# DLRM tower on one core: blocks of two tiles, nine one-hot tables, paired row transposes, 26x26 products

### Which function is being tuned?

```python
e = jnp.stack([tbl_0[ids[:, 0]], ..., tbl_25[ids[:, 25]]], axis=1)      # 2048 x 26 x 128
sd = jnp.einsum('bfd,bd->bf', e, dense)                                 # 26
ss = jnp.einsum('bfd,bgd->bfg', e, e)
iu, ju = jnp.triu_indices(26, k=1)
z = jnp.concatenate([dense, sd, ss[:, iu, ju]], axis=1)                 # 128 + 351
h = jnp.concatenate([z, dense], axis=1)                                 # 607
h = jnp.maximum(h @ W_top1 + b_top1, 0.0)                               # 607 x 512
h = jnp.maximum(h @ W_top2 + b_top2, 0.0)                               # 512 x 256
return h @ W_top3                                                       # 256 x 1
```

### Which lines change?

Blocks have two tiles instead of four, so that the one-hot multiplications have 256 columns. The one-hot tables are 6 in the first block, 8 in the second and 9 in the other six; the eighth and the ninth are tables of 1250 rows (24 and 6), in ten chunks of 125. Two tables make one unit and share a PSUM bank; one compare fills up to four chunks. The compare reads int32 ids from SBUF and row numbers from PSUM. The groups of the network are seven of two tiles and two of one. With 64 or 32 rows in a tile group, one transpose in `rows` takes two or four features. The products are 26x26 (vectors 1 to 26 against 0 to 25). Half of the copies of `rows` go to ScalarE. The ring of gathered rows has 8 slots instead of 10. The second dense part of `W_top1` and some tables are loaded later, into rooms that others leave.

```diff
-BLOCK = 4
-E_RING = 10
+BLOCK = 2
+WIDE = BLOCK * P
+E_RING = 8
-HOT_RING = 4
+HOT_RING = 3
+HOT_WIDE = 4
+ID_RING = 3
-HOT_TABLES = [7, 7, 7, 7]
-GROUPS = [4, 4, 4, 2, 2]
+HOT = [0, 7, 8, 10, 15, 22, 23, 24, 6]
+HOT_TABLES = [6, 8, 9, 9, 9, 9, 9, 9]
+GROUPS = [2, 2, 2, 2, 2, 2, 2, 1, 1]
...
             def pick(s):
...
-                pe.wait_ge(hot_made, s + 1)
-                nc.tensor.matmul(pick_ps[u % 2][:, :], tab_hi[0:KR, i, c, :], hots[0:KR, s % HOT_RING, :],
+                if k == 0:
+                    pe.wait_ge(hot_made, a + 1)
+                out = pick_ps[u % 2][:, half * WIDE:(half + 1) * WIDE]
+                nc.tensor.matmul(out, tab_hi[0:KR, chunk_at[i] + c, :], hots[0:KR, a % HOT_RING, k, :],
                                  start=(c == 0), stop=False)
-                nc.tensor.matmul(pick_ps[u % 2][:, :], tab_lo[0:KR, i, c, :], hots[0:KR, s % HOT_RING, :],
-                                 start=False, stop=(c == KC - 1)).then_inc(hot_used, 1)
+                mm = nc.tensor.matmul(out, tab_lo[0:KR, chunk_at[i] + c, :], hots[0:KR, a % HOT_RING, k, :],
+                                      start=False, stop=(c == chunks[i] - 1))
+                if k == w - 1:
+                    mm.then_inc(hot_used, 1)
...
-                        mm = nc.tensor.matmul(gram_ps[h][QUAD * j:QUAD * (j + 1), q * V:(q + 1) * V],
-                                              flat[:, s * V:s * V + QUAD], flat[:, s * V:(s + 1) * V],
+                        mm = nc.tensor.matmul(gram_ps[h][QUAD * j:QUAD * j + C, q * C:(q + 1) * C],
+                                              flat[:, s * V + 1:(s + 1) * V], flat[:, s * V:s * V + C],
                                               start=True, stop=True)
...
             def rows(g, fill):
...
-                for i, f in enumerate(fill):
-                    mm = nc.tensor.transpose(mlp_ps[b][0:w, i * P:(i + 1) * P],
-                                             gram[:, f, 0:GROUPS[g], :].rearrange("p k q -> p (k q)"), ident[:, :])
+                for i, f in enumerate(fill[::per]):
+                    n = min(per, fill[-1] + 1 - f)
+                    mm = nc.tensor.transpose(mlp_ps[b][0:n * w, i * P:(i + 1) * P],
+                                             gram[:, f * w:(f + n) * w], ident[:, :])
...
-                nc.vector.tensor_scalar(hots[0:KR, s % HOT_RING, :], (id_rows[:, u % 2, :] if u < FIRST else ids_ps[:, :])[0:KR, :], row_of[0:KR, c:c + 1], None,
-                                        ALU.is_equal).then_inc(hot_made, 1)
+                nc.vector.tensor_tensor(
+                    hots[0:KR, a % HOT_RING, 0:w, :],
+                    id_rows[0:KR, u % ID_RING, at:at + WIDE].unsqueeze(1).to_broadcast([KR, w, WIDE]),
+                    row_of[0:KR, row:row + w].unsqueeze(2).to_broadcast([KR, w, WIDE]),
+                    ALU.is_equal).then_inc(hot_made, 1)
...
-                    gram[:, :, k, QUAD // 2 * h:QUAD // 2 * (h + 1)].rearrange("p g q -> p q g"),
-                    gram_ps[h][:, 0:QUAD // 2 * V].rearrange("p (q g) -> p q g", g=V)[:, :, 0:V - 1],
+                    gram_of(g)[:, :, k, QUAD // 2 * h:QUAD // 2 * (h + 1)],
+                    gram_ps[h][:, 0:QUAD // 2 * C].rearrange("p (q f) -> p f q", f=C),
...
-                    op = nc.scalar.copy(slot[:, :, pos:pos + n].rearrange("p s v -> p v s"),
-                                        turn_ps[:, i * P:(i + n) * P].rearrange("p (v s) -> p v s", v=n))
+                    op = nc.scalar.copy(slot[:, :, pos:pos + n],
+                                        turn_ps[:, i * P:(i + n) * P].rearrange("p (v s) -> p s v", v=n))
```

More of the change, by code:

```diff
@@ L68, in dlrm_kernel @@
     V = F + 1
-    PAIRS = V * (V - 1) // 2
+    C = V - 1
+    PAIRS = V * C // 2
     N1, N2 = w2.shape
@@ L74, in dlrm_kernel @@
     assert PC * CH == PAIRS and PC <= P and sum(GROUPS) == TILES and B == P * TILES
[L76 to L79, removed]
+    NH = len(HOT)
     BLOCKS = TILES // BLOCK
-    assert len(hot) >= NH == HOT_TABLES[0] and len(HOT_TABLES) == BLOCKS
-    units = [(n, i) for n in range(BLOCKS) for i in range(HOT_TABLES[n])]
-    units_to = [sum(HOT_TABLES[:n]) for n in range(BLOCKS + 1)]
-    UNITS = len(units)
-    FIRST = units_to[1]
+    assert len(HOT_TABLES) == BLOCKS and max(HOT_TABLES) == NH
+    chunks = [tables[f].shape[0] // KR for f in HOT]
+    assert all(tables[f].shape[0] == KR * n for f, n in zip(HOT, chunks))
+    chunk_at = [sum(chunks[:i]) for i in range(NH + 1)]
+    kinds = sorted(set(chunks))
+    row_at = {n: sum(kinds[:k]) for k, n in enumerate(kinds)}
+    slot_of = [sorted(HOT).index(f) for f in HOT]
+    units = [(n, range(i, min(i + 2, HOT_TABLES[n]))) for n in range(BLOCKS) for i in range(0, HOT_TABLES[n], 2)]
+    UNITS = len(units)
+    units_to = [sum(m < n for m, _ in units) for n in range(BLOCKS + 1)]
+    hot_groups, steps = [], []
+    for u, (n, pair) in enumerate(units):
+        for half, i in enumerate(pair):
+            for c in range(0, chunks[i], HOT_WIDE):
+                w = min(HOT_WIDE, chunks[i] - c)
+                steps += [(len(hot_groups), k) for k in range(w)]
+                hot_groups.append((u, half, i, c, w))
+    STEPS, HOTS = len(steps), len(hot_groups)
+    hots_to = [sum(x[0] < u for x in hot_groups) for u in range(UNITS + 1)]
+    steps_to = [sum(chunks[i] for _, pair in units[:u] for i in pair) for u in range(UNITS + 1)]
+    first_use = {}
+    for a, (u, half, i, c, w) in enumerate(hot_groups):
+        first_use.setdefault(i, a)
     members = []
     for t in range(TILES):
-        arrive = [0] + [f + 1 for f in range(F) if f not in hot[:HOT_TABLES[t // BLOCK]]]
+        arrive = [0] + [f + 1 for f in range(F) if f not in HOT[:HOT_TABLES[t // BLOCK]]]
         members.append([arrive[g:g + GATHER_GROUP] for g in range(0, len(arrive), GATHER_GROUP)])
@@ L98, in dlrm_kernel @@
     XW = P * V
-    PAD = QUAD - V
-    first_pair = [g * (V - 1) - g * (g - 1) // 2 for g in range(V)]
+    first_pair = [g * C - g * (g - 1) // 2 for g in range(V)]
     g_first = [sum(GROUPS[:g]) for g in range(len(GROUPS))]
@@ L107, in dlrm_kernel, with steps_after @@
     group_of = [g for g, w in enumerate(GROUPS) for _ in range(w)]
[L110 to L116, removed]
+    BURSTS = 4
+    AHEAD = 1
+    def steps_after(t, i):
+        n, k = divmod(t * BURSTS + i + 1 + AHEAD, BLOCK * BURSTS)
+        here, then = steps_to[units_to[min(n + 1, BLOCKS)]], steps_to[units_to[min(n + 2, BLOCKS)]]
+        return here + (then - here) * k // (BLOCK * BURSTS)
     def mixed(picks, others):
@@ L123, in mixed @@
         return out if others else list(picks)
-    BURSTS = 4
-    TURN_AFTER = [0, 1, 1, 2, 3]
-    FILLS = [range(r, min(r + J, V - 1)) for r in range(0, V - 1, J)]
+    TURN_AFTER = [0, 1, 1, 2, 3, 3]
+    ROWS_FILL = 8
+    FILLS = [range(r, min(r + ROWS_FILL, C)) for r in range(0, C, ROWS_FILL)]
     rows_of = lambda g: [("rows", g, r) for r in FILLS]
+    rows_on_dve = lambda fill: (FILLS.index(fill) - len(FILLS)) % 2 == 1
     pairs_of = lambda g: [("pairs", g, c) for c in range(CH)]
@@ L138, in dlrm_kernel @@
     late = {part: [] for part in ("layer1", "layer2", "layer3")}
+    for i in range(HOT_TABLES[1], NH):
+        after[0, 1 + 2 * (i - HOT_TABLES[1])] += [("table", i, 0)]
+    after[2, 0] += [("w1_add", 0, 0)]
     for g, e in enumerate(g_last[:-1]):
-        after[e + 1, 0] += rows_of(g)[:4]
-        after[e + 1, 1] += rows_of(g)[4:]
+        after[e + 1, 0] += rows_of(g)[:2]
+        after[e + 1, 1] += rows_of(g)[2:]
         after[e + 1, 2] += pairs_of(g)[:1]
@@ L173, in at_first @@
         out = []
-        for s in range(steps_before(0)):
+        n = steps_after(0, -1)
+        table_after = {chunk_at[i] - 3 * HOT_WIDE: i for i in range(2, HOT_TABLES[1])}
+        assert max(table_after) < n
+        for s in range(n):
             out.append(("pick", 0, s))
+            out += [("table", table_after[s], 0)] if s in table_after else []
             out += [("turn", 0, g) for g in range(len(members[0]))
-                    if s + 1 == steps_before(0) * (4 * len(members[0]) + 6 * (g + 1)) // (10 * len(members[0]))]
+                    if s + 1 == n * (4 * len(members[0]) + 6 * (g + 1)) // (10 * len(members[0]))]
         return out
-    def at_start_of(t):
-        return before[t] + [("turn", t, g) for g in range(len(members[t]) if TILES - ALONE <= t < TILES else 0)]
     use_at = {}
@@ L199, in dlrm_kernel @@
         ids_sb = sb("ids_sb", [P, TILES * F], I32)
-        row_of_i = sb("row_of_i", [P, KC], I32)
-        row_of = sb("row_of", [P, KC])
+        row_of_i = sb("row_of_i", [P, sum(kinds)], I32)
         rows_in = sb("rows_in", [P, E_RING, GATHER_GROUP, D])
[L203 to L209, removed]
+        vecs = sb("vecs", [P, X_SLOTS, XW])
+        tab_hi = sb("tab_hi", [P, chunk_at[NH], D], F32R)
+        tab_lo = sb("tab_lo", [P, chunk_at[NH], D], F32R)
+        id_rows = sb("id_rows", [P, ID_RING, 2 * WIDE], I32)
```

(162 more changed lines are left out.)

112 lines of the change are left out of this document (53 added, 59 removed).

### What did one profiled run look like?

How to read it: one execution, slowest core, us unless ns; L and a number is a source line. 1 busy time by engine, 2 the same in 40 slices (tenths; PEclk the granted TensorE clock), 3 DMA queues, 4 the chain that set the end, 5 groups by cost and what they waited for, 6 DMA issues and landing times.

```text
span 435.5 us, 12100 instructions
## 1 busy us (share of the span) xinstructions
PE 350.0 (80%) x5358; PEld 251.8 (58%) x5358; DVE 201.2 (46%) x412; ACT 179.7 (41%) x321; POOL 297.8 (68%) x311
## 2 busy tenths in 40 slices
PE   1898674777658697798978997997978697998997
PEld 1676553555546574555647874554647554577776
DVE  3996564453527664355443684455423210031320
ACT  3464452442525353354435263455414533533112
POOL 6887777777777777777777777777777777770000
PEclk9999898595959989899997799899988898996999
DMA  7869322332323332224223232232222222220000
GB/s 217 225 166 253 106 87 79 81 81 59 102 54 86 86 75 60 80 76 87 62 72 84 76 89 73 65 85 52 60 56 61 53 56 56 50 56 15 2 2 1
DMA packets 19759, 34.67 MB, mean 80 GB/s; under 512 B 7090, under 2 KB 9778, under 8 KB 19708
## 3 DMA queue, kind: packets, MB, share of 16 engines
q0 software_dynamic: 9728, 19.94, 17.6%
q1 hardware_dynamic: 9980, 13.97, 12.0%
HBM read 33.88 MB, written 0.01 MB: 78 GB/s over the span
## 4 chain that ended last, share of the span: by engine, by line
POOL 58%; issue 19%; PE 15%; DMA 4%; ACT 2%; DVE 1%; POOLq 0%
POOL rows_in L358 58%; DMA rows_in<-tbl,ids_sb 4%; PE mlp_ps L464 3%; PE mlp_ps L453 3%; PE turn_ps L380 2%; PE gram_ps L411 1%; PE mlp_ps L449 1%; PE mlp_ps L424 1%; PE mlp_ps L475 1%; PE mlp_ps L435 1%; ACT vecs L643 1%; ACT vecs L631 1%; PE pick_ps L396 1%; PE pick_ps L394 1%; DMA ids_sb<-ids 1%
## 5 line engine op out<-in xcount | busy, mean ns | idle before, releaser
L358 POOL DMA_INDIRECT rows_in<-tbl,ids_sb x304 | 297.0, 977 | 94.4 <-issue 91.2
L523 DVE TENSOR_SCALAR hots<-ids_ps,row_of 125x512 fp32r<-125x512 f32 x168 | 119.1, 745 | 135.3 <-PE pick_ps L396 90.8
L631 ACT COPY vecs<-turn_ps 128x128 f32<-128x128 f32 (+3 forms) x128 | 95.7, 838 | 112.4 <-PE turn_ps L380 112.4
L394 PE MATMUL pick_ps<-hots,tab_hi 125*128 125x512 f32 x224 | 109.2, 487 | 10.8 <-DVE hots L523 10.8
L380 PE MATMUL turn_ps<-ident,rows_in 128*128 128x128 f32 x320 | 57.3, 306 | 55.2 <-DMA rows_in<-tbl,ids_sb 52.8
L396 PE MATMUL pick_ps<-hots,tab_lo 125*128 125x512 f32 x224 | 95.6, 427 | 0.0
L380 PEld LDWEIGHTS turn_ps<-ident,rows_in 128*128 128x128 f32 x320 | 37.3, 151 | 65.8 <-DMA rows_in<-tbl,ids_sb 59.9
L411 PEld LDWEIGHTS gram_ps<-vecs 128*32 128x32 f32 x4096 | 47.4, 114 | 38.9 <-ACT vecs L631 18.9
L411 PE MATMUL gram_ps<-vecs 128*32 128x27 f32 x4096 | 56.0, 200 | 14.3 <-ACT vecs L631 9.4
L394 PEld LDWEIGHTS pick_ps<-hots,tab_hi 125*128 125x128 f32 x224 | 47.3, 211 | 22.7 <-issue 11.8
L396 PEld LDWEIGHTS pick_ps<-hots,tab_lo 125*128 125x128 f32 x224 | 47.5, 212 | 9.2 <-issue 2.9
(11 more groups left out here) (29 smaller groups left out, 136.9 us busy)
## 6 DMA issues: line engine op xcount, KB each, us to landing
id_rows<-id_columns SPq DMA_DIRECT2D x28, 256.0 KB
rows_in<-tbl,ids_sb POOLq DMA_INDIRECT x304, 2.5
h<-tbl SPq DMA_DIRECT2D x3, 448.0 KB
gram<-tbl SPq DMA_DIRECT2D x3, 448.0 KB
rows_in<-dense SPq DMA_DIRECT2D x16, 64.0 KB, 3.4
w_pairs<-W_top SPq DMA_DIRECT2D x3, 234.0 KB
w_dense<-W_top SPq DMA_DIRECT2D x2, 256.0 KB
w_sb<-W_top SPq DMA_DIRECT2D x1, 512.0 KB
```

The source lines that it names most:

```text
L358: nc.gpsimd.indirect_dma_start(rows_in[:, k % E_RING, i, :], None, tables[f], bass.IndirectOffsetOnAxis(ap=ids_sb[:, t * F + f:t * F + f + ...
L394: nc.tensor.matmul(pick_ps[u % 2][:, :], tab_hi[0:KR, i, c, :], hots[0:KR, s % HOT_RING, :], start=(c == 0), stop=False)
L523: nc.vector.tensor_scalar(hots[0:KR, s % HOT_RING, :], (id_rows[:, u % 2, :] if u < FIRST else ids_ps[:, :])[0:KR, :], row_of[0:KR, c:c + ...
L631: op = nc.scalar.copy(slot[:, :, pos:pos + n].rearrange("p s v -> p v s"), turn_ps[:, i * P:(i + n) * P].rearrange("p (v s) -> p v s", v=n))
```

### How fast was the old version?

| what | value |
|---|---|
| time, median of 3 runs | 437.63 us (437.07 to 439.73) |
| the profiled execution | 437.82 us, span 435.5 us |
| TensorE matmul (PE) busy | 350.0 us, 80% |
| GpSimd (POOL) busy | 297.8 us, 68% |
| VectorE (DVE) busy | 201.2 us, 46% |
| ScalarE (ACT) busy | 179.7 us, 41% |
| granted TensorE clock, mean | 0.91 of full |
| chain that ended last | POOL 58%, issue 19%, PE 15%, DMA 4% |

### Faster or slower?

The edit saved 5.9% of the run time.

The changed kernel takes 413.01 us (median of 4 runs, 411.22 to 417.53), against 438.2 us before it on the same chips. The ratio is 0.941 with a 95% interval of 0.935 to 0.946, so it is about 26 us faster. One of the four runs was disturbed and the comparison leaves it out. The profiled execution took 414.79 us, with a span of 412.9 us.

What follows compares the result with a forecast made beforehand. Gathers on GpSimd bound the kernel before; after, TensorE bounds it or shares the bound. TensorE's 350 us at full clock become 368, about 400 with start and waiting, 405 us with waits between turns, picks and copies; range 390 to 421.

Steps and rivals of the forecast that it cites:

- 24 fewer are worth 30 us: Gathers on GpSimd: 280 left, at 1.25 to 1.28 us each; GpSimd ends about 30 us earlier, near 363 us.
- The cost of a pick of 256 columns: One-hot multiplications on TensorE: between 0.115 and 0.15 us each, taken as 0.12; 0.16 or more would mean a slower kernel.
- 104 us for the old picks against 137 us for the new: Picks on TensorE: from 448 multiplications of 512 columns to 1140 of 256, 33 us more.
- The load of TensorE: TensorE's whole work at full clock: 318 us before, about 350 us after, which become 368 us at a clock of 0.95.
- 22 us a tile: TensorE's time for each tile after the change, against 21.3 us of GpSimd for 17 gathers.
- The clock of 0.95: TensorE's clock after the change; 0.77 where it idled most before, 0.87 and 0.97 where busier; turns 350 us into 368.
- The two smaller terms: TensorE: fewer turns and rows give back 4 to 6 us; network weights, loaded for 256 and 128 columns, cost about 5.
- The bound moves to TensorE, or is shared.: Limit after the change: TensorE at 22 us a tile against GpSimd's 21.3 us, so no longer GpSimd alone.
- the term for what is left behind the last gather: End of the kernel: transposes and network after the last gather, 28 to 35 us instead of 43, through groups of one tile.
- On the GpSimd side: Whole kernel by GpSimd alone: gathers end near 363 us, then 28 to 35 us remain, about 395 us.
- The sum over TensorE: Whole kernel by TensorE: 368 us, with start and waiting about 400 us, some waits between turns, picks and copies to 405.
- The terms that the forecast names beside its 368 us: TensorE not working: 10 us before the first pick, a few microseconds waiting in the prologue and at the end.

### Why the prediction came out as it did

The forecast was 405 us (390 to 421), and the kernel takes 413.0 us.

**The main cause.** It was forecast that gathers bound the kernel, and that 24 fewer are worth 30 us. That is what happened. With 24 gathers left out and nothing else changed (what lies in the ring is transposed and multiplied all the same), the kernel before took 406.7 us instead of 436.8 us, and its last gather was issued 29 us earlier. With the two added tables taken back and the rest of the change kept, it took 441.4 us, 1% slower than the kernel before. The gain of the change is the gathers of two tables. The rest of it makes room for those tables and costs about 5 us: the change takes the time to 0.941 of the kernel before, the missing gathers alone to 0.929.

**The cost of a pick of 256 columns.** It was put between 0.115 and 0.15 us, taken as 0.12, from the 0.24 us between two of 512 and the transposes of 128. Measured: 0.118 us from start to start. The Trainium skill, "TensorE: Matmul & The Clock Gate", section "Back-to-back issue gap", gives columns / 2.4 + 2.5 ns as the gap of an isolated multiplication at the full clock, an estimate of 109 ns for 256 columns; the trace is 9 ns above it. The Trainium skill, "TensorE: Matmul & The Clock Gate", section "LDWEIGHTS (loading the stationary operand)", gives columns / 1.2 ns for a weight load, an estimate of 107 ns for 128 columns. That agrees with the trace, where a load hides behind the 118 ns of 256 columns.

The sum set 104 us for the old picks against 137 us for the new. The rows that it names give 448 x 0.24 = 107.5 us. Later in the same trace two of 512 columns start 0.23 us apart (217.27 and 217.50 us), so the slip changes little.

**The load of TensorE.** It was forecast to grow from 318 to about 350 us at full clock, with a busy time of 368 us. Measured: 368.3 us busy at a clock of 0.954, which is 351 us. The forecast of 22 us a tile holds too: the same six multiplications of the network's first layer start at 158.20, 202.75 and 246.88 us, 44.3 us apart on average, for two tiles. The clock of 0.95 was a guess between rows of the kernel before. The measured 0.954 comes from 0.89 in the first 100 us, 1.00 from 100 to 366.5 us and 0.85 behind the last turn. The two smaller terms, 4 to 6 us less for turns and rows and 5 us more for the network, weren't measured apart; only the sum is confirmed.

**"The bound moves to TensorE, or is shared."** It is shared. Between 100 and 340 us TensorE is busy 39.8 to 40.0 of 40 us and GpSimd issues without a pause. With the low half of the picks of the two added tables left out, 130 multiplications, the changed kernel took 409.8 us. With 24 more gathers left out it took 413.0 us, and with both left out 400.1 us. Neither alone brings what it holds, 15 and 30 us. A tile costs TensorE 22.2 us and GpSimd 17 x 1.25 = 21.3 us, and the ring of gathered rows takes up the difference: at the last turn TensorE is about 5 us behind.

**The step that failed.** It is the term for what is left behind the last gather: "28 to 35 us instead of 43". It measured 55.0 us (357.9 to 412.9 us). About 8.6 us of it go by until the last turn is done, 5 us more than before, since TensorE is behind. The other 46.4 us are mostly the network of the last four tiles, with the last products, rows and pairs, and TensorE's work in them is 33.5 us at full clock, as it was before (33.4 us). Smaller groups do not make it less: the network of tiles 12 and 13 comes behind the last turn in both kernels, and with the last two groups of one tile made one of two the work was 31.4 us. Instead of falling, that stretch grew by 6.6 us, half by a lower clock and half by idle time. On the GpSimd side, where the forecast was 395 us, the error was partly made good by a last gather 5 us earlier than the 363 us forecast.

The sum over TensorE, which gave the 405 us, missed elsewhere: TensorE idles 44.6 us instead of the 37 us that 405 us leave beside 368. Only 7.0 us of it lie behind the last turn. 35.0 us lie in the first 100 us, where TensorE waited 17.5 us for the ones and zeros of the picks and 13.2 us for gathered rows. The terms that the forecast names beside its 368 us, 10 us before the first pick and a few microseconds of waiting in the prologue and at the end, make some 385 us and not the 400 us that it went on with. About 15 us had no term of their own, and they cover waits of the first 100 us that it did not name. So 405 us came within 8 us of the measured time partly by luck.

**What stays open.** Of the 6.6 us, the 3.2 us of idle time are waits of TensorE: 4.7 us in nine waits behind the last turn, where it was 1.6 us in three. 1.7 us are for ScalarE's copies of the row transposes, which come in fills of eight features where they came in fours, 1.7 us for ScalarE's outputs of the network's layers, and the rest for VectorE's copies. Why the clock is lower there isn't settled. With 24 more gathers left out, the same 463 matmul instructions with 7.4 us of idle time ran at a clock of 0.92 and the stretch took 44.3 us. In the changed kernel, and with 130 picks less, with both less, and with the two added tables taken back, it was 0.85 to 0.87 and 46.3 to 47.2 us; in the kernel before it was 0.93. With the last two groups of one tile made one of two, work and idle time fell by 3 us together, but the clock was 0.81 and the stretch took 44.8 us. In that run TensorE was busy 7.3 us in ten, with its two longest waits (1.3 and 1.2 us) there, at a granted clock of 0.87; in the next ten it was busy 9.4 us and the clock was 0.50 (1.2 GHz). A drop behind a stretch with waits agrees with the Trainium skill, "TensorE: Matmul & The Clock Gate", Part 1, section "What's actually happening" ("activity releases the throttle"). But nearly the same waits went with 0.92 in one run and 0.85 in another, so the waits alone don't settle it. Putting the copies back on VectorE in fours wasn't tried.

The 5 us by which the last gather comes earlier than the count of gathers explains (357.9 us, against 363.0 us with as many gathers in the kernel before) are gained in the first 63 us: the 44th gather starts at 63.0 us, where the 40th started at 63.3 us. Up to there 9 gathers take over 1 us instead of the usual 0.94 us, where it was 17. No run isolates the reason.

### What carries over to other kernels?

When one engine's count of equal pieces sets the time (here 1.25 us for each gather), a change is worth the pieces it takes off that engine, until the engine that takes over their work is full as well; compute both engines' time for one tile at full clock, 22.2 and 21.3 us here, and expect the gain to stop where they meet. At such a point, taking work off one engine alone shows next to nothing, and only taking it off both shows the limit. What follows the last piece is a term of its own: count its work from the order of the program, and don't assume that finer groups shorten it.

### What did the runs show of the hardware?

- A full TensorE got a better clock: 0.98 to 1.00 in every stretch of 40 us from 100 to 340 us, where the kernel before had 0.77 to 1.00 in stretches that it filled for 28 to 36 us. Part of the added work was paid in this way: at full clock it grew by 33 us (318 to 351 us), the busy time by 18 us only (350.0 to 368.3 us).
- Copying four transposed vectors with the samples outermost, so that each run of writes is contiguous, takes ScalarE 673 ns for 128x512 (mean from 100 to 340 us), where 1186 ns were needed with the vectors outermost (mean from 100 to 380 us). ScalarE's busy time stayed level (178.4 us against 179.7 us) although it took over half of the row copies. No run tested the layout by itself.
